# A two-layer sparse graph network on one core: row numbers stored for the last stage, its differences in two f16 parts, gathered rows normalized on ScalarE, and ranking in turns of 16 columns

**Trace summary.** One profiled execution on the slowest core, in us unless ns is written; L12 is line 12 of the kernel. 1 busy time (PEld: TensorE's weight loads), 2 busy tenths in 40 slices (PEclk: granted clock), 3 DMA queues, 4 the chain that ended last, 5 costly groups with the idle time before them and its releaser, 6 DMA issues. The chain is left out here.

```text
span 4019.6 us, 91086 instructions
## 1 busy us (share of the span) xinstructions
PE 3058.4 (76%) x18561; PEld 1953.7 (49%) x18561; DVE 3394.0 (84%) x14919; ACT 2061.9 (51%) x4963; POOL 2698.1 (67%) x2895
## 2 busy tenths in 40 slices
PE   0244427777777777777777399999999999999998
PEld 0011116566555555555666255555555555555554
DVE  8844439999999999999999488888888888888888
ACT  0000017777677677767777144545544554555454
POOL 0266647777777777777777376666666666666664
PEclk9966759999999999999999699999999999999999
DMA  1000026665566565655655366666666666676664
GB/s 48 1 1 1 1 31 120 119 117 119 111 120 119 113 121 120 118 112 119 119 117 120 85 170 169 173 168 168 174 169 168 169 174 168 168 171 171 169 168 133
DMA packets 513673, 492.31 MB, mean 122 GB/s; under 512 B 218528, under 2 KB 487328, under 8 KB 513152
## 3 DMA queue, kind: packets, MB, share of 16 engines
q1 hardware_dynamic: 454976, 385.28, 36.1%
q0 software_dynamic: 58304, 102.98, 17.3%
HBM read 331.19 MB, written 156.77 MB: 121 GB/s over the span
## 5 line engine op out<-in xcount | busy, mean ns | idle before, releaser
L2536 POOL DMA_INDIRECT s_rows<-h_dram,s_idx x1044 | 989.3, 948 | 534.6 <-DVE s_idx L2743 277.3
L2111 POOL DMA_INDIRECT m_xg<-in_x_dram,m_idx x522 | 519.1, 994 | 143.8 <-issue 72.0
L2646 PE MATMUL sp_g<-s_wb,s_hT 128*128 128x512 f16 x2349 | 608.5, 379 | 0.0
L2659 PE MATMUL sp_g<-s_proj,s_onehot 128*128 128x384 f16 x3132 | 594.2, 326 | 0.0
L2636 PE MATMUL sp_p<-s_lhs,s_dT 128*128 128x384 f32 x1044 | 463.8, 526 | 93.6 <-DVE s_proj L2771 93.0
L2567 ACT ACTIVATE s_proj<-sp_p,s_share 128x384 f16<-128x384 f32 (+1 forms) x522 | 298.0, 571 | 377.6 <-PE sp_p L2636 377.6
L2120 POOL TENSOR_SCALAR m_h<-m_xg,m_mv,m_rs 128x128 f32<-128x128 f32 x522 | 477.9, 919 | 17.1 <-DVE m_rs L2319 6.4
L2127 POOL TENSOR_TENSOR m_q_rows<-m_x1s,m_h1s 128x384 f32<-128x384 f32 x261 | 259.7, 995 | 247.3 <-ACT m_h1s L2184 137.1
L710 POOL DMA_INDIRECT lists_src<-p_ent,p_pos x256 | 249.4, 974 | 254.8 <-issue 223.1
L2659 PEld LDWEIGHTS sp_g<-s_proj,s_onehot 128*128 128x128 f16 x3132 | 306.3, 98 | 231.2 <-issue 58.4
L2771 DVE SCALAR_TENSOR_TENSOR s_proj<-sp_p,s_share,s_proj 128x384 f16<-128x384 f32 (+1 forms) x522 | 320.1, 613 | 75.2 <-ACT s_proj L2567 75.2
(11 more groups left out here) (262 smaller groups left out, 7949.3 us busy)
## 6 DMA issues: line engine op xcount, KB each, us to landing
m_x<-in_x_dram SPq DMA_DIRECT2D x261, 192.0 KB
h_dram<-m_h1s SPq DMA_DIRECT2D x261, 192.0 KB
q_dram<-m_q_rows SPq DMA_DIRECT2D x261, 192.0 KB
s_h_rows<-h_dram SPq DMA_DIRECT2D x261, 192.0 KB
s_q_rows<-q_dram SPq DMA_DIRECT2D x261, 192.0 KB
out_dram<-s_out_rows SPq DMA_DIRECT2D x261, 192.0 KB
s_erow<-lists_dst SPq DMA_DIRECT2D x261, 128.0 KB
s_erow<-lists_src SPq DMA_DIRECT2D x261, 128.0 KB
```

The source lines that it names most:

```text
L2111: G_.indirect_dma_start(out=xg[:, st.slot(4), q, :], out_offset=None, in_=x[:, :], in_offset=bass.IndirectOffsetOnAxis(ap=idx[:, st.slot(4 ...
L2536: G_.indirect_dma_start(out=rows[:, s4, q, :], out_offset=None, in_=h1_dram[0:G * GROUP, :], in_offset=bass.IndirectOffsetOnAxis(ap=idx[:, ...
L2646: T.matmul(bank[:, t, :], hT[:, st.slot(4), of, t * P:(t + 1) * P], wb[:, w, :], start=(q == 0), stop=False, skip_group_check=True)
L2659: mm = T.matmul(ps_g[s2][:, t, 0:H3], onehot[:, st.slot(4), k, t * P:(t + 1) * P], proj[:, s2, k, w, :], start=False, stop=(k == 1 and w = ...
```

**Timings so far.**

| what | value |
|---|---|
| time, median of 3 runs | 4011.75 us (4011.28 to 4018.98) |
| the profiled execution: its own time | 4021.37 us |
| its span in the profile | 4019.6 us |
| busy share: PE, PEld, DVE, ACT, POOL | 76%, 49%, 84%, 51%, 67% |
| 500 to 1000 us, busy: PE, DVE, ACT, POOL | 330.27, 418.22, 310.20, 355.12 us |
| 1000 to 2080 us (first layer), busy: PE, DVE, ACT, POOL | 817.62, 1029.99, 777.66, 821.47 us |
| 2450 to 3900 us (second layer), busy: PE, DVE, ACT, POOL | 1373.21, 1245.34, 727.74, 997.36 us |
| the same stretch: granted clock of TensorE, DMA share | 1.00, 0.67 |
| the list scatters: 256, mean of one | 974 ns |

**Task.**

```python
edge_index = jnp.stack([src, dst])
h = jnp.maximum(_layernorm(x, axis=-1), 0.0)
x = x + _L0_gnn_ref(h, edge_index, W1, b1, W2, b2)       # layer 1
h = jnp.maximum(_layernorm(x, axis=-1), 0.0)
x = x + _L1_gnn_ref(h, src, dst, W_in, b_in, W_out, b_out, w_ih, w_hh, b_ih, b_hh)  # layer 2

# layer 1: maximum of messages over the edges that end at a node
x_col = x[col]
feat = jnp.concatenate([x_col, x[row] - x_col], axis=-1)
h = jax.nn.relu(feat @ W1 + b1)
messages = h @ W2 + b2
out = jax.ops.segment_max(messages, col, num_segments=x.shape[0])

# layer 2: means over edges in both directions, then a GRU cell
feat_in = h @ W_in.T + b_in
feat_out = h @ W_out.T + b_out
a_in = _seg_mean(feat_in[src], dst, N)
a_out = _seg_mean(feat_out[dst], src, N)
a = jnp.concatenate((a_in, a_out), axis=1)
h = _gru_cell(a, h, w_ih, w_hh, b_ih, b_hh)
```

**Patch.** Four things are changed.

1. The row numbers that the last stage gathers by are stored in DRAM (`rows_dram`): those of the list by destination by the first layer, one more small store per turn, and those of the list by source at the end of `prepare_sorted`, after its list has been read back. The last stage loads them with two small DMAs per turn and no longer computes them on VectorE (`row_numbers`).
2. In the last stage the differences are split into two f16 parts, the high one on ScalarE (`high_part`) and the low one on VectorE (`low_part`). They are transposed as four f16 tiles instead of two f32 ones, copied from PSUM as 512 f16 elements instead of 256 f32 ones, and each projection is three f16 products instead of one f32 product. The weights are split once (`wq`).
3. In the first layer the two gathered tiles are normalized on ScalarE with the three own ones, instead of on GpSimd; the shifts `nm` and `nm1` are each one instruction instead of three; `edge_ranks` is gone, and its subtraction is in the comparison of `edge_slots`.
4. `HALF` is 8 instead of 16: a turn of the ranking takes 16 columns instead of 32.

```diff
+    rows_dram = [nc.dram_tensor(f"rows_{by}", (G * P, 2), I32, kind="Internal").ap() for by in ("dst", "src")]
...
-    HALF = 2 * U
+    HALF = U
...
+            sp.dma_start(filled[:, :, :], lists[1][0:G * P, :].rearrange("(p g) e -> p g e", p=P)).then_inc(s_filled, 16)
+            sp.wait_ge(s_rows, 1)
+            sp.dma_start(rows_dram[1].rearrange("(p g) i -> p g i", p=P), row_i[:, :, :]).then_inc(s_out, 16)
...
-            for u in range(U):
+            for u in range(U // 2):
...
-            link(V.tensor_scalar(kept_i[:, 3:4], kept_i[:, 0:1], 5, None, ALU.arith_shift_right))
+            link(V.tensor_scalar(kept_i[:, 3:4], kept_i[:, 0:1], 4, None, ALU.arith_shift_right))
...
+            link(V.tensor_scalar(list_i[:, :], list_i[:, :], 7, None, ALU.arith_shift_right))
+            link(V.tensor_scalar(list_n[:, :], list_i[:, :], float(GROUP), -1.0, ALU.mult, ALU.add))
...
+            v.wait_ge(s_filled, 16)
+            link(V.scalar_tensor_tensor(out=row_i[:, :, 0], in0=filled[:, :, 0], scalar=256.0, in1=filled[:, :, 1], op0=ALU.mult, op1=ALU.add))
+            link(V.tensor_tensor(list_n[:, :], list_n[:, :], filled[:, :, 2], ALU.add))
+            V.tensor_scalar(row_i[:, :, 1], list_n[:, :], 0.0, float(G * GROUP - 1), ALU.max, ALU.min).then_inc(s_rows, 1)
...
-        after(sp, "srt", st, per=2)
+        after(sp, "idx", st, per=2)
...
-        landed(sp, d_lst, st, back=2)
+        landed(sp, d_lst, st, back=2, per=32)
...
+        sp.dma_start(rows_dram[0][bass.ds(st.t * P, P), :], idx[:, st.slot(4), :]).then_inc(d_lst[st.slot(2)], 16)
...
-    fixed_loop(sp, G, [(0, edges_in), (6, x_in), (5, list_out), (14, rows_out)], SPAN)
...
+    fixed_loop(sp, G, [(0, edges_in), (6, x_in), (6, list_out), (14, rows_out)], SPAN)
...
-        after(pool, "h", st, per=3, back=4)
-        after(pool, "hg", st, per=2, back=4)
+        after(pool, "h", st, per=5, back=4)
...
-    def normalize(st):
-        pool.wait_ge(S["rs"], st.count(4) - 3)
-        after(pool, "tn", st, back=2)
-        pool.sem_inc(S["go"], 1)
-        for q in range(2):
-            G_.tensor_scalar(h[:, st.slot(2), 3 + q, :], xg[:, st.slot(4), q, :], mv[:, st.slot(2), 3 + q, 0:1], rs[:, st.slot(4), 3 + q:4 + q],
-                             ALU.subtract, ALU.mult).then_inc(S["hg"], 1)
...
-    fixed_loop(pool, G, [(6, gather), (8, normalize), (13, carried)], SPAN)
+    fixed_loop(pool, G, [(6, gather), (13, carried)], SPAN)
...
-        after(act, "rs", st, per=4, back=2)
+        after(act, "rs", st, per=2, back=2)
...
-        for q in range(TILES):
-            A.activation(h[:, st.slot(2), q, :], x3[:, st.slot(UN), q, :], ACT.Identity, bias=nm[:, st.slot(4), q:q + 1],
+        for q in range(5):
+            rows = x3[:, st.slot(UN), q, :] if q < TILES else xg[:, st.slot(4), q - TILES, :]
+            A.activation(h[:, st.slot(2), q, :], rows, ACT.Identity, bias=nm[:, st.slot(4), q:q + 1],
...
-        after(pe, "h", st, per=3)
-        after(pe, "hg", st, per=2)
+        after(pe, "h", st, per=5)
...
-    def edge_ranks(st):
-        landed(v, d_win, st)
-        after(v, "sorted", st, back=UN)
-        V.tensor_scalar(slot[:, st.slot(UN), :], win[:, st.slot(UN), :, 0], first_rank[:, bass.ds(st.t, 1)], None,
-                        ALU.subtract).then_inc(S["slot"], 1)
...
-        after(v, "slot", st)
+        landed(v, d_win, st)
...
-            V.tensor_scalar(oneh[:, st.slot(2), c, :], iota_slot[:, :], slot[:, st.slot(UN), c:c + 1], None,
-                            ALU.is_equal).then_inc(S["oneh"], 1)
+            V.tensor_scalar(oneh[:, st.slot(2), c, :], iota_slot[:, :], first_rank[:, bass.ds(st.t, 1)], win[:, st.slot(UN), c, 0:1],
+                            ALU.add, ALU.is_equal).then_inc(S["oneh"], 1)
...
+        landed(v, d_lst, st, back=4, per=32)
...
-        v.wait_ge(S["rs"], st.count(4) - 3)
-        for q in range(TILES):
-            V.tensor_scalar(nm[:, st.slot(4), q:q + 1], mv[:, st.slot(2), q, 0:1], rs[:, st.slot(4), q:q + 1], -1.0,
-                            ALU.mult, ALU.mult).then_inc(S["rs"], 1)
+        v.wait_ge(S["rs"], st.count(2) - 1)
+        V.scalar_tensor_tensor(out=nm[:, st.slot(4), :], in0=mv[:, st.slot(2), :, 0], scalar=-1.0, in1=rs[:, st.slot(4), :],
+                               op0=ALU.mult, op1=ALU.mult).then_inc(S["rs"], 1)
...
-        v.wait_ge(S["rs1"], st.count(4) - 3)
-        for q in range(TILES):
-            V.tensor_scalar(nm1[:, st.slot(2), q:q + 1], mv1[:, st.slot(2), q, 0:1], rs1[:, st.slot(2), q:q + 1], -1.0,
-                            ALU.mult, ALU.mult).then_inc(S["rs1"], 1)
...
-    fixed_loop(v, G, [(12, add_x), (8, scales), (8, shifts), (12, statistics1), (5, row_numbers), (12, averages1), (2, edge_ranks),
+        v.wait_ge(S["rs1"], st.count(2) - 1)
+        V.scalar_tensor_tensor(out=nm1[:, st.slot(2), :], in0=mv1[:, st.slot(2), :, 0], scalar=-1.0, in1=rs1[:, st.slot(2), :],
+                               op0=ALU.mult, op1=ALU.mult).then_inc(S["rs1"], 1)
...
+    fixed_loop(v, G, [(12, add_x), (8, scales), (8, shifts), (12, statistics1), (5, row_numbers), (12, averages1),
...
+        split = sb("split", [P, 2, 2, 2 * D], F16)
...
-        after(sp, "idx", st, per=2, back=4)
+        after(sp, "diff", st, back=4)
...
+        for k in range(2):
+            sp.dma_start(idx[:, st.slot(4), k, :], env["rows_dram"][k][bass.ds(st.t * P, P), :]).then_inc(d_idx[st.slot(4)], 16)
...
-        after(pool, "idx", st, per=2)
+        landed(pool, d_idx, st, per=32)
...
-                                  in_offset=bass.IndirectOffsetOnAxis(ap=idx[:, s4, q:q + 1], axis=0)
+                                  in_offset=bass.IndirectOffsetOnAxis(ap=idx[:, s4, q % 2, q // 2:q // 2 + 1], axis=0)
...
-        after(pool, "dT", st, back=2)
+        after(pool, "dlo", st, back=2)
...
+    def high_part(st):
+        after(act, "diff", st)
+        after(act, "dT", st, back=2)
+        A.copy(split[:, st.slot(2), 0, :], diff[:, st.slot(2), :]).then_inc(S["dhi"], 1)
...
-        A.copy(dT[:, st.slot(2), :], ps_t[:, 0:2 * P]).then_inc(S["dTe"], 1)
+        A.copy(dT[:, st.slot(2), :], ps_t[:, 0:2 * P].bitcast(F16)).then_inc(S["dTe"], 1)
...
-                        (6, high_projection(1))])
+                        (5, high_part), (6, high_projection(1))])
...
-        after(pe, "diff", st)
+        after(pe, "dlo", st)
...
-            mm = T.transpose(ps_t[:, k * P:(k + 1) * P], diff[:, st.slot(2), k * D:(k + 1) * D], ident_f[:, :])
+            for w in range(2):
+                mm = T.transpose(ps_t[:, (2 * k + w) * D // 2:(2 * k + w + 1) * D // 2].bitcast(F16),
+                                 split[:, st.slot(2), w, k * D:(k + 1) * D], ident_h[:, :])
...
-            T.matmul(ps_p[:, 0:H3], dT[:, s2, k * P:(k + 1) * P], lhs[:, k, :], start=True, stop=True).then_inc(S["pj"], 1)
+            for q, (w, of) in enumerate(((0, 0), (1, 0), (0, 1))):
+                mm = T.matmul(ps_p[:, 0:H3], dT[:, s2, (2 * k + of) * P:(2 * k + of + 1) * P], wq[:, w, k, :],
+                              start=(q == 0), stop=(q == 2))
+            mm.then_inc(S["pj"], 1)
...
+    link(V.tensor_copy(wq[:, 0, :, :], lhs[:, 0:2, :]))
+    link(V.tensor_tensor(wq[:, 1, :, :], lhs[:, 0:2, :], wq[:, 0, :, :], ALU.subtract))
...
-    def row_numbers(st):
-        s4, s8 = st.slot(4), st.slot(UN)
-        landed(v, d_ent, st, per=64)
-        landed(v, d_gat, st, back=4, per=64)
-        V.scalar_tensor_tensor(out=idx[:, s4, 0:2], in0=ent[:, s8, :, 0], scalar=256.0, in1=ent[:, s8, :, 1],
-                               op0=ALU.mult, op1=ALU.add).then_inc(S["idx"], 1)
-        V.tensor_scalar(idx[:, s4, 2:4], ent[:, s8, :, 2], base_f[:, bass.ds(st.t, 1)], 0.0,
-                        ALU.add, ALU.max).then_inc(S["idx"], 1)
...
+        landed(v, d_ent, st, per=64)
...
+    def low_part(st):
+        s2 = st.slot(2)
+        after(v, "dhi", st)
+        V.tensor_tensor(split[:, s2, 1, :], diff[:, s2, :], split[:, s2, 0, :], ALU.subtract).then_inc(S["dlo"], 1)
...
-    fixed_loop(v, G, [(8, reset_part), (8, before_tanh), (2, row_numbers), (4, degrees), (4, shares), (8, step_size), (6, low_projection(0)),
-                      (8, step_taken), (5, low_h), (8, new_rows), (6, low_projection(1)), (4, one_hots)])
+    fixed_loop(v, G, [(8, reset_part), (8, before_tanh), (4, degrees), (4, shares), (8, step_size), (6, low_projection(0)),
+                      (8, step_taken), (5, low_h), (5, low_part), (8, new_rows), (6, low_projection(1)), (4, one_hots)])
```

More of the change, by code:

```diff
@@ L573, in prepare_sorted @@
     ones_f, ones_b, ident_f, before, not_before = (env[k] for k in ("ones_f", "ones_b", "ident_f", "before", "not_before"))
-    looped, other_i, first_edge, first_rank = (env[k] for k in ("looped", "other_i", "first_edge", "first_rank"))
+    looped, other_i, first_edge, first_rank, rows_dram = (env[k] for k in ("looped", "other_i", "first_edge", "first_rank", "rows_dram"))
     GP = G + G % 2
-    HALF = 2 * U
+    HALF = U
```

(60 more changed lines are left out.)

16 lines of the change are left out of this document (8 added, 8 removed).

**Effect.** The edit saved 6.1% of the run time.

The kernel takes 3767.53 us at the median (3764.35 to 3772.8) where the kernel before took 4011.64 us (the median of four runs): the ratio is 0.9389, with 0.9372 to 0.9405 as its 95% interval, 244 us less. The forecast was 3780 us.

A forecast was written before the change was run, and what follows sets the result against it. The prediction took a closed circle of waits to bound the last stage, and VectorE, then ScalarE, the first layer: 4012 - 105 - 150 + 20 = 3777 us, forecast as 3780, with 3690 to 3890 holding it 8 times in 10.

The forecast's parts named there:

- The circle of the last stage: Last stage: s_ru, VectorE to its first projection, second projection and one-hot products set the 6.50 us turn; 105 us off.
- a discount: Last stage: 0.45 us off the turn by both terms together, taken as 0.4, for 261 turns 105 us.
- the two halves of that sum: Last stage: row numbers out of the circle, about 0.20 us; three f16 products, 0.48 us where the f32 product took 0.75.
- ScalarE becomes the new bound: First layer: two more normalizations at 0.42 us make ScalarE bound at 5.4 to 5.5 us a turn; 150 us off.
- The ranking's loss: Ranking: up to 30 us more GpSimd waiting, some 8 us at the end, fewer scatters against it; 20 us lost.
- The strongest way to the other side: Both layers: added loads and ScalarE's longer list keep old turns, ranking loses up to 40 us; 4050 us; slower 0.04.

**Why the prediction was right, and where its reasons were not.**

The main cause of the 244 us, in one sentence: two small pieces of VectorE work went away, one in each layer, where VectorE stood in the way of all others 261 times. Merging six one-column shifts of the first layer into two instructions made the kernel before 121 us faster by itself (4010.24 to 3888.83 us), and with the row numbers of the last stage, and nothing else, put back on VectorE the changed kernel took 96 us longer (3863.5 us). The f16 products carry 52 us: with the f32 product put back alone it took 3819.51 us. These three do not simply add, since each was measured beside a different rest.

- **The circle of the last stage was right.** The prediction said that one turn is set by the sigmoid on ScalarE (`s_ru`), VectorE up to its first projection, the second projection on TensorE and the one-hot products, and that taking out the row numbers (0.20 us) and putting three f16 products for one f32 one (0.27) shorten it: 105 us, with a discount. The last stage became 110.7 us shorter, 0.43 us a turn (6.58 to 6.15), and both terms came out: from the sigmoid to the second projection the mean fell from 4.32 to 4.14 us, and from there to the one-hot products from 0.75 to 0.50. Moving only the shares out of the circle, behind the first projection, gave another 47 us with not one instruction fewer, which shows that the order within the circle sets the turn.
- **Undone singly, the two halves of that sum come to 148 us, not 111.** The product back alone is 52 us, the row numbers back alone are 96. In the changed kernel the row numbers, put back on VectorE, fall beside GpSimd's subtraction and wait for it: the first of the two instructions took 352 ns at the median instead of 149, and the two together 35 us more over all turns than in the kernel before. A single undoing thus measures a part beside the others, and not its share.
- **The first layer came out as forecast (141.5 us against 150) for another reason than given.** The step that failed is "ScalarE becomes the new bound". After the change VectorE is still the fullest engine (913.86 of 950 us, ScalarE 879.76). Putting the merged shift one place later in VectorE's list, where it takes 149 ns at the median instead of 518, made the kernel 61 us faster with ScalarE's work unchanged. The prediction took 0.8 us a turn off VectorE; its busy time fell by 0.49, from 904.55 / 150 = 6.03 to 913.86 / 165 = 5.54 us. Two terms were left out: the merged shift reads two tensors and ran beside an addition on GpSimd, which it had to wait out (0.35 us a turn), and the comparisons that took over the subtraction got longer (272 to 323 ns each, four a turn).
- **That the number fits all the same is in part luck.** The prediction subtracted from a short turn of 6.03 us and ended at 5.4 to 5.5; the mean turn was 1627.1 / 260 = 6.26 us before and 1485.6 / 260 = 5.71 after. Both ends were about a quarter of a microsecond too low, and the difference came out nearly right (0.54 instead of 0.57). Only with the shift one place later did the turn reach 1416.1 / 260 = 5.45 us, with VectorE and ScalarE then equally busy (896.15 and 896.06 of 950 us).
- **Two of the parts gave little or nothing.** With the gathered rows normalized on GpSimd again the kernel took 3775.34 us, 8 us more and hardly beyond the scatter: it is a trade, in which the comparisons run faster without GpSimd's arithmetic (323 instead of 376 ns) and the merged shift slower (519 instead of 175, all as means). With `edge_ranks` put back it took 3766.05 us, the same: leaving it out saved 0.23 us a turn and cost 0.15 us in the comparisons and, among smaller changes, 0.09 us in a merged shift that waits longer (519 instead of 434 ns).
- **The ranking's loss was right in kind and too large in size.** The prediction said 20 us, from a wait of GpSimd once per turn that the shorter turns double. It did double (31.7 to 62.6 us), but the 16 scatters left out and the earlier start took back most of it; the first averages came 9.5 us later, 4.5 of them by the last scatter (531.9 to 536.4 us) and 5 in the step behind it, in which the list is read back. With turns of 32 columns put back alone the kernel took 3755.27 us, 12 us less, so this part made the kernel slower, by 6 us before the first layer and by 6 in it that stay unexplained. The cause is one place in VectorE's list: it copied the second half's columns, and stood there until that half's scatters had landed, before it gave out the first half's positions. In the other order the waits fell to 4.6 us and the kernel took 3711.31 us.
- **One gain was not in the sum.** The stretch between the last averages of the first layer and the first output rows got 9.5 us shorter; with the row numbers back on VectorE it was 107.5 us, at least as long as before (104.8), so it came from the stored row numbers: the first gather starts 53.4 us after the last averages of the first layer instead of 67.0. It offset the ranking's loss, and the forecast of 3780 us missed 3767.53 by 12 us.
- **The strongest way to the other side did not come.** It was that the two added loads in front of the gathers and ScalarE's longer list would keep the turns as long as before. The share of DMA time in the last stage went from 0.67 to 0.73, but the last stage got 110.7 us shorter, and of GpSimd's 292.6 us of idle time before the gathers the profile puts 244.4 down to issuing, and none of note to the added loads.

What stays open: with turns of 32 columns put back, the first layer too was 6 us shorter (1479.5 against 1485.6 us), though nothing of it was edited; runs that left it alone otherwise gave 1483.2 to 1488.8 us. That VectorE was held by GpSimd's difference in the last stage is read from the trace; taking the difference off GpSimd wasn't tried. What the two added loads cost by themselves wasn't measured.

**What to carry to other kernels.**

Find the closed circle of waits that sets a turn and read it instruction by instruction; then ask of each engine's list which stage in front of the circle's next step does not belong to it. Three changes of order alone (shift, shares, columns) took the kernel from 3767.53 to 3596.12 us, ratio 0.8975 to the kernel before. When a small VectorE instruction takes two or three times its shortest duration, look at what GpSimd does at its end before merging or splitting it.

**What the runs showed of the hardware.**

A VectorE instruction of 128x5 elements that reads two tensors took 164 ns at its shortest and 518 ns at the median, up to 871, when GpSimd added two 128x384 f32 tensors (1.00 us) beside it. All 243 of them that took over 200 ns ended 18 to 25 ns after the addition, and the addition itself kept its length (990 to 1007 ns in all turns). The wait stands in the profile as duration of the VectorE instruction, and not as idle time before it. One place later it took 149 ns at the median. The same shift as `tensor_scalar` with one f32 tensor and a column as scalar took 200 to 216 ns in all 1305 cases, 1146 of them beside the same addition.

A `scalar_tensor_tensor` from two f16 columns to int32, 128x2, was held in the same way beside GpSimd's subtraction of 128x256 f32: 352 ns at the median instead of 149. A `tensor_scalar` from f16 to int32 on 128x2 elements took 216 ns at the median, but over 0.3 us in 12 turns of 261, up to 722 ns; in 10 of these it had started about 0.06 us after the subtraction and ended 0.04 us after it. So in this form reading a single tensor did not keep it from waiting.

A comparison of 128x128 f16 with two columns as scalars took 307 ns at the median of the first layer (1044 cases), and the same comparison with one column 249 ns (1044 cases, with `edge_ranks` put back). Four of them a turn cost 0.23 us more, as much as the subtraction that they took over.
